# Moving the last sequences' sorting pieces to tiles' heads, and making the tables in finer pieces

**Profile.** How to read it: one execution, slowest core, us unless ns; L and a number is a source line. 1 busy time by engine, 2 the same in 40 slices (tenths; PEclk the granted TensorE clock), 3 DMA queues, 4 the chain that set the end, 5 groups by cost and what they waited for, 6 DMA issues and landing times.

```text
span 1462.8 us, 37274 instructions
## 1 busy us (share of the span) xinstructions
PE 1380.3 (94%) x11022; PEld 1188.6 (81%) x11022; DVE 1099.5 (75%) x4926; ACT 971.9 (66%) x3363; POOL 912.3 (62%) x1797
## 2 busy tenths in 40 slices
PE   6999999999999999999999996997999999999997
PEld 4788887787877878878877774897889999999997
DVE  4778888888888888888888884665776666666665
ACT  3999888888888888888888783342333343333442
POOL 2657677677677776776776765555634444444443
PEclk9999999999999999999999998999999999999999
DMA  8400100101111111111111012121121111111110
GB/s 193 135 28 22 43 24 23 43 23 30 36 23 38 28 23 43 23 23 44 23 28 38 19 31 43 39 35 31 34 39 40 41 35 40 36 28 35 35 36 8
DMA packets 76413, 56.53 MB, mean 39 GB/s; under 512 B 32735, under 2 KB 69954, under 8 KB 76224
## 3 DMA queue, kind: packets, MB, share of 16 engines
q1 hardware_dynamic: 65120, 35.75, 9.6%
q0 software_dynamic: 11104, 18.44, 5.0%
HBM read 37.00 MB, written 19.03 MB: 38 GB/s over the span
## 4 chain that ended last, share of the span: by engine, by line
PE 40%; POOL 32%; DVE 12%; issue 8%; ACT 5%; DMA 1%; DVEq 1%; SPq 0%; POOLq 0%; ACTq 0%
PE bank L927 9%; PE bank L432 7%; POOL vn L1392 6%; PE bank L434 6%; PE bank L433 6%; DVE s_sb L1841 5%; PE bank L915 5%; POOL token_ids L641 4%; PE bank L1579 4%; ACT s_sb L1725 3%; PE bank L1564 3%; POOL rstd L456 1%; POOL hmod L1377 1%; POOL rstd L1369 1%; POOL rrms L1381 1%
## 5 line engine op out<-in xcount | busy, mean ns | idle before, releaser
L1725 ACT ACTIVATE s_sb<-s_sb,smin 128x256 f32<-128x256 f32 (+1 forms) x1024 | 454.2, 454 | 102.9 <-DVE smin L1841 102.3
L1841 DVE CUSTOM_DVE_ANT_0 s_sb<-bank,causal 128x256 f32<-128x256 f32 (+1 forms) x1024 | 297.0, 351 | 19.8 <-PE bank L1564 19.4
L1392 POOL TENSOR_TENSOR vn<-v_sb,rz 128x256 f32<-128x256 f32 x256 | 160.8, 628 | 170.2 <-DVE rz L1832 169.5
L997 ACT ACTIVATE act_sb<-bank 128x512 f32<-128x512 f32 x138 | 82.6, 599 | 212.1 <-PE bank L434 212.0
L774 POOL DMA_INDIRECT out_dram<-y_sb,ids_sb x69 | 75.9, 1100 | 228.3 <-DVE y_sb L1090 217.2
L1564 PE MATMUL bank<-qk_sb 64*128 64x256 f32 (+1 forms) x2048 | 202.2, 337 | 2.2 <-DVE v_sb L1823 2.2
L1725 ACT ACTIVATION_READ_ACCUMULATOR s_sb<-s_sb,smin 128x1 f32 x1024 | 203.5, 199 | 0.0
L1579 PE MATMUL bank<-s_sb,vn 128*64 128x256 f32 (+1 forms) x2048 | 196.3, 334 | 2.1 <-POOL vn L1392 2.1
L432 PE MATMUL bank<-wgu_hi,hT_hi 128*128 (+1 forms) x483 | 182.3, 377 | 14.7 <-DVE y_sb L1088 7.6
L1564 PEld LDWEIGHTS bank<-qk_sb 64*128 64x128 f32 x2048 | 166.1, 187 | 36.8 <-issue 21.2
L927 PE MATMUL bank<-wd,hidT 128*128 (+1 forms) x1518 | 181.3, 275 | 1.1 <-ACT hidT L1002 1.1
(11 more groups left out here) (241 smaller groups left out, 3304.5 us busy)
## 6 DMA issues: line engine op xcount, KB each, us to landing
mod_bc<-mod_table SPq DMA_DIRECT2D x32, 192.0 KB, 3.1
mod_bc<-mod_rows SPq DMA_DIRECT2D x32, 128.0 KB, 3.2
token_rows<-hrow SPq DMA_DIRECT2D x32, 128.0 KB
token_rows<-x_all SPq DMA_DIRECT2D x32, 128.0 KB
token_rows<-mod_bc SPq DMA_DIRECT2D x32, 128.0 KB
stage<-in_L_attn_W_qkv_dram SPq DMA_DIRECT2D x1, 1536.0 KB, 8.1
token_rows<-cw SPq DMA_DIRECT2D x32, 48.0 KB, 1.7
ids_sb<-token_ids,place_sb POOLq DMA_INDIRECT x72, 2.7
```

The source lines that it names most:

```text
L1392: pool.tensor_tensor(vn[:, j % 4].rearrange("p k (h d) -> p k h d", d=DH), v_sb[:, :, j * P:(j + 1) * P].rearrange("p k (h d) -> p k h d", ...
L1725: ins = act.activation(s_sb[:, n, cols], s_sb[:, n, cols], ACT.Exp, bias=smin[:, n, k:k + 1], scale=-1.0, accum_out=zsum[:, j % 4, k, h:h ...
L1841: ins = dve.tensor_tensor_reduce(s_sb[:, n, cols], pS[j % 2 * 2 + h][:, cols], causal[:, cols], 1.0, 3e38, ALU.add, ALU.min, smin[:, n, k: ...
```

**Old kernel.**

| | before |
|---|---|
| median of 3 runs | 1467.1 us (1465.75 to 1467.83) |
| the profiled execution's own time | 1464.77 us |
| its span | 1462.8 us |
| PE busy | 1380.3 us, 94% |
| DVE busy | 1099.5 us, 75% |
| ACT busy | 971.9 us, 66% |
| POOL busy | 912.3 us, 62% |

**Task.**

```python
h = layernorm(x) * (1 + ca) + sa
x = x + ga * attention(h)                  # 16 heads of 64, softmax over the query axis, causal
h = layernorm(x) * (1 + cb) + sb
scores = sigmoid(h @ gate_weight.T)        # 32 experts in 4 groups of 8
sc = scores + gate_bias
group_scores = top_k(sc per group, 2).sum()
gmask = the 2 best groups; topidx = top_k(sc masked to them, 6)
tw = scores[topidx] / (sum + 1e-20) * 0.2
routed = sum over the 6 experts of tw * (silu(h @ w_gate) * (h @ w_up)) @ w_down
shared = (silu(h @ shared_gate) * (h @ shared_up)) @ shared_down
anchor = one of 16 small experts, by topidx[:, 0] // 2
x = x + gb * (routed + shared + 0.1 * anchor)
```

**Change tried.**

- The pieces of the last three sequences on VectorE move from the end of a tile to its head, behind the result, and each into a tile after the one in which GpSimd makes its input. GpSimd's making of the places and its scatter of the indices become two functions, in different tiles for the last sequences. The last pieces of TensorE and ScalarE move by two tiles.
- Both tables are made in 11 pieces in place of 6. The first counts 20 sequences in place of 24, so it covers 34 tiles in place of 42; its pieces go, two to a sequence, into sequences 24 to 29. GpSimd's first gathers, which were two lumps in the last sequence, become five single steps from the 31st sequence on.
- The two groups of a tile lie side by side in the table, and one load of two registers fetches both; VectorE loads those of the next tile in the middle of a tile, where it loaded its own at the head.

Only changed lines are shown where nothing around them is needed.

```diff
@@ -46,7 +46,7 @@
...
-    COUNTED = 24
+    COUNTED = 20
...
@@ -634,7 +634,9 @@
...
-            alone(pool, place_step, base + 5, 9)
+
+        def scatter_ids(pool, s, par):
+            alone(pool, place_step, s * PLACE_STEPS + PLACE_STEPS, 9)
...
@@ -675,57 +677,64 @@
...
+            pairs = table[:, cols, :]
...
+            elif part == 1:
...
-            elif part == 1:
+            elif part == 2:
...
-            elif part == 2:
+            elif part == 3:
...
+            elif part == 4:
+                now = ends[:, 1]
...
-            elif part == 3:
...
+            elif part == 5:
...
-            elif part == 4:
+            elif part == 6:
...
+            elif part == 7:
...
-            else:
+            elif part == 8:
...
-                then(dve.tensor_copy(table[:, 1, cols], w0))
+                then(dve.tensor_copy(pairs[:, :, 1:2], row(w0)))
...
+            elif part == 9:
...
+            else:
...
-                dve.tensor_copy(table[:, 0, cols], w0).then_inc(table_made, 1)
+                dve.tensor_copy(pairs[:, :, 0:1], row(w0)).then_inc(table_made, 1)
...
@@ -733,8 +742,14 @@
...
-        def groups_of(eng, c):
-            return [eng.value_load(table[0:1, i, bass.ds(c, 1)], min_val=0, max_val=N_GROUP - 1) for i in range(2)]
+        def group_registers(eng, name, sets):
+            return [[eng.alloc_register(f"{name}{i}_{r}") for i in range(2)] for r in range(sets)]
+
+        def load_groups(eng, regs, c):
+            eng.reg_load(regs[c % len(regs)], table[0:1, c, :])
+
+        def groups(eng, regs, c):
+            return [eng.snap(r, min_val=0, max_val=N_GROUP - 1) for r in regs[c % len(regs)]]
...
@@ -758,15 +773,15 @@
...
-                for c in range(3):
-                    ids_gather(pool, c, c)
-            else:
+            if step < 3:
+                ids_gather(pool, step, step)
+                return
+            if step == 3:
...
-                for c in range(2):
-                    gather(pool, c, c, 0)
+            gather(pool, step - 3, step - 3, 0)
...
@@ -788,14 +803,14 @@
                 elif c == 3:
                     wants(pool, NB - 3)
                     modulate2(pool, NB - 1, 1)
-                elif c == 4:
+                elif c == 5:
                     weigh(pool, NB - 3, 1)
-                elif c == 5:
-                    scatter_ids(pool, NB - 3, 1)
                 elif c == 6:
                     one_more(pool, NB - 2)
+                    places(pool, NB - 3, 1)
                 elif c == 7:
                     selection(pool, NB - 2)
+                    scatter_ids(pool, NB - 3, 1)
                 elif c == 8:
                     group_scores(pool, NB - 2)
                 elif c == 9:
@@ -805,19 +820,24 @@
...
+                    places(pool, NB - 2, 0)
+                elif c == 12:
...
+                elif c == 13:
...
-                elif c == 12:
...
+                elif c == 14:
...
-                elif c == 13:
+                elif c == 15:
...
-                elif c == 14:
+                elif c == 16:
...
-                elif c == 15:
+                elif c == 17:
+                    places(pool, NB - 1, 1)
+                elif c == 18:
...
-                elif c == 16:
+                elif c == 19:
...
@@ -969,14 +982,14 @@
...
-                load_groups(c + 1, slot + 1)
+                load_groups(pe, regs, c + 1)
...
-                    ga, gb = groups(slot - 1)
+                    ga, gb = groups(pe, regs, c - 1)
...
-            load_groups(0, 0)
+            load_groups(pe, regs, 0)
...
@@ -1092,56 +1105,65 @@
             def routing(c):
                 if c == 0:
                     stats(dve, NB - 1)
+                elif c == 1:
                     sort_groups(dve, NB - 3)
-                elif c == 1:
+                elif c == 2:
                     group_ranks(dve, NB - 3)
-                elif c == 2:
+                elif c == 3:
                     largest(dve, NB - 3)
-                elif c == 3:
+                elif c == 4:
                     pick(dve, NB - 3)
+                elif c == 5:
                     sums_of_picks(dve, NB - 3)
-                elif c == 6:
+                elif c == 7:
                     sigmoids(dve, NB - 2)
-                elif c == 7:
+                elif c == 8:
                     sort_groups(dve, NB - 2)
-                elif c == 8:
+                elif c == 9:
                     group_ranks(dve, NB - 2)
-                elif c == 9:
+                elif c == 10:
                     largest(dve, NB - 2)
-                elif c == 10:
+                elif c == 11:
                     pick(dve, NB - 2)
+                elif c == 12:
                     sums_of_picks(dve, NB - 2)
+                elif c == 13:
                     sigmoids(dve, NB - 1)
-                elif c == 11:
+                elif c == 14:
                     sort_groups(dve, NB - 1)
-                elif c == 12:
+                elif c == 15:
                     group_ranks(dve, NB - 1)
-                elif c == 13:
+                elif c == 16:
                     largest(dve, NB - 1)
-                elif c == 14:
+                elif c == 17:
                     pick(dve, NB - 1)
+                elif c == 18:
                     sums_of_picks(dve, NB - 1)
-                elif 16 <= c < 16 + TABLE_PARTS:
-                    table_part(dve, 1, c - 16)
+                elif 19 <= c < 19 + TABLE_PARTS:
+                    table_part(dve, 1, c - 19)
 
             def tile(c, slot, n):
                 ring = slot % 2
-                if c in (0, FULL):
-                    dve.wait_ge(table_made, 2 if c else 1)
-                ga, gb = groups_of(dve, c)
+                ga, gb = groups(dve, regs, c)
                 if not below(c, 2):
                     result(c - 2, (slot - 2) % RING)
+                routing(c)
                 product(c, 0)
                 weighted(c, slot, ring, 0, ga)
                 shared_product(c, ring)
                 if not below(c, 1):
                     turned(c - 1)
+                if c + 1 == FULL:
+                    dve.wait_ge(table_made, 2)
+                load_groups(dve, regs, c + 1)
                 product(c, 1)
                 anchors(c, slot, ring, ga, gb)
                 input_low(c + 1, 1 - ring)
                 weighted(c, slot, ring, 1, gb)
-                routing(c)
-
+
+            regs = group_registers(dve, "dve_group", 2)
+            dve.wait_ge(table_made, 1)
+            load_groups(dve, regs, 0)
             dve.memset(hid[:, :, 10 * P:11 * P], 0.0).then_inc(hid_padded, 1)
             dve.wait_ge(hid_padded, 1)
             input_low(0, 0)
@@ -1468,13 +1490,14 @@
...
+                        places(pool, b - 3, 1 - par)
...
-                    if is_last(b) and u in (1, 2):
-                        first_gathers(pool, u - 1)
+                    if 0 <= (b - NB + 2) * QUADS + u < 5:
+                        first_gathers(pool, (b - NB + 2) * QUADS + u)
...
@@ -1910,8 +1933,9 @@
...
-                    if u % 2 and COUNTED + 4 <= b < COUNTED + 4 + TABLE_PARTS // 2:
-                        table_part(dve, 0, (b - COUNTED - 4) * 2 + u // 2)
+                    part = (b - COUNTED - 4) * 2 + u // 2
+                    if u % 2 and 0 <= part < TABLE_PARTS:
+                        table_part(dve, 0, part)
...
```

More of the change, by code:

```diff
@@ L164, in adaln_block_kernel @@
         table_sb = sb("table_sb", [P, BUCKETS * NTILE])
-        bucket = sb("bucket", [P, LIST - min(FULL, LIST - FULL)])
-        work = sb("work", [P, 2, LIST - min(FULL, LIST - FULL)])
+        bucket = sb("bucket", [P, max(FULL, LIST - FULL)])
+        work = sb("work", [P, 2, max(FULL, LIST - FULL)])
         iota_c = sb("iota_c", [P, LIST])
         iota_p = sb("iota_p", [P, 1])
-        table = sb("table", [P, 2, LIST], U32)
+        table = sb("table", [P, LIST, 2], U32)
         rows_of = sb("rows_of", [P, LIST], U32)
@@ L618, in places_out, with places @@
             act.activation(ahead[:].rearrange("p k n -> p (k n)"), src[:, 0:KT * BUCKETS], ACT.Copy).then_inc(ahead_done, 1)
-        def scatter_ids(pool, s, par):
+        def places(pool, s, par):
             base = s * PLACE_STEPS
@@ L651, in totals_out @@
             act.activation(totals_sb[:], src[:, TOTALS], ACT.Copy).then_inc(totals_out_done, 1)
-        TABLE_PARTS = 6
+        TABLE_PARTS = 11
         table_steps = [0]
@@ L941, in down @@
                 one(10, wd[:, WT, :], stop=True).then_inc(down_done, 1)
[L943 to L950, removed]
+            regs = group_registers(pe, "pe_group", 3)
             def tile(c, slot, n):
-                ga, gb = groups(slot)
+                ga, gb = groups(pe, regs, c)
                 ring = slot % 2
@@ L987, in ffn_tensor @@
             pe.wait_ge(y_step, last)
-            ga, gb = groups(last)
+            ga, gb = groups(pe, regs, last)
             down(last, ga, gb)
@@ L1020, in tile @@
```

(2 more changed lines are left out.)

**After the run.** New time over old: 0.983, so faster.

| | before | after |
|---|---|---|
| median of 4 runs each | 1466.74 us (1465.75 to 1467.83) | 1441.66 us (1440.66 to 1443.23) |
| ratio | | 0.983, 95% interval 0.9813 to 0.9847 |
| span of the profiled execution | 1462.8 us | 1438.9 us |
| PE busy | 1380.3 us, 94% | 1374.4 us, 96% |
| DVE busy | 1099.5 us | 1097.0 us |

What follows compares the result with a forecast made beforehand. TensorE was taken to set the pace of the last 69 tiles. Gains of 10 us idle, 2 us clock, 2 us loads and earlier tiles, and 1 us attention gave 1467.1 - 15 = 1452 us, range 1445 to 1460 us.

Steps and rivals of the forecast that it cites:

- TensorE sets the pace in the quiet tiles, and the loss lies before 1096 us: Feed-forward stage from about 904 us: undisturbed tile 7.58 us on TensorE; 18.7 us lost over 64 tiles, nearly all before 1096 us.
- The largest piece is VectorE's wait of 5.48 us for the group scores behind a scatter of indices: At a tile's end VectorE waits 5.48 us for GpSimd; its late result then leaves TensorE idle 5.09 us.
- The sorting pieces go behind the result, so that the waits go: VectorE's pieces behind the result, one tile after GpSimd's: this wait, smaller ones and the slow clock after them should go.
- The paired loads take a stall from the head: Paired register loads issued in mid-tile remove a stall at the tile's head; 2 us counted from loads and earlier tiles.
- the sum of the gains, 14 us for the tiles and 1 us for the attention stage: Feed-forward tiles: 10 us of idle, 2 us of clock, 2 us from loads and earlier tiles; attention stage 1 us.
- loads and earlier tiles: Feed-forward stage: 2 us of gain counted from the register loads and earlier tiles, part of the 14 us.
- The discount for a late GpSimd: Around the two tiles with index scatters: a late GpSimd listed as not recovered, with no size of its own.
- "1 us" for the attention stage: Attention stage: same table work and first gathers only spread thinner, 20 sequences' worth instead of 24, given 1 us of gain.
- The other side, VectorE too slow in every tile: Mid-tile loads and head pieces make VectorE set every tile: 0.3 us in 69 tiles, about 1474 us; slower given 0.05.

**Why the forecast had the side right and the size wrong.**

**The main cause of the gain: VectorE no longer sets the pace of the first 21 tiles.** TensorE needs 7.57 us for a tile, VectorE's own work takes 5.5 us, so 2.1 us were free for the pieces of the last sequences' choice of experts. Before, into these 2.1 us had to go the wait for what GpSimd made in the same tile (up to 5.5 us), the piece (0.3 to 2.3 us), and two register loads, with up to 1.4 us of bare waiting behind a piece. The first 21 intervals between results (from result 0, the first tile's, to result 21) took 181.0 us where 21 quiet tiles take 159.1 us; now they take 162.1 us, and that is 18.9 of the 23.9 us by which the traced span is shorter. No one of the parts is the cause alone: added to the kernel before, the new loads alone gave 11 us, the lag of one tile alone 11 us, the lag with the loads 14 us, the lag with the place at the tile's head 16 us (each with some 2.4 us to either side). The lag means that VectorE's piece runs one tile later, with its input made a tile ahead. Without the early first table, the change gave 20 us. What lifts 14 and 16 us to 20 us is not shown by a run of its own; the rows point at GpSimd's scatters of indices, which the change moves into tiles of their own.

**"TensorE sets the pace in the quiet tiles, and the loss lies before 1096 us": right.** Between result 21 and the last full tile nothing was gained (349.2 us where it was 348.4 us).

**"The largest piece is VectorE's wait of 5.48 us for the group scores behind a scatter of indices": right as a mechanism, and a small part of the gain.** Moving the scores ahead of that scatter, with all else as before, gave 4 us (1461.18 us against 1465.24 us of the kernel before). The rest was spread as 0.3 to 2.2 us over most of the tiles with a piece.

**"The sorting pieces go behind the result, so that the waits go": one half of it did the work.** The forecast named the place behind the result and the lag of one tile together. With the pieces back at the ends of their tiles the changed kernel took 1441.95 us, the same. The lag took the waits for GpSimd away (with the lag alone none is left; with the lag and the heads one of 2.6 us stands behind a scatter of indices), and the place at the head is one of two ways to hide the register loads.

**"The paired loads take a stall from the head", put at 2 us together with the earlier tiles: mis-sized when alone, and not needed at the end.** Alone they gave 11 us; taken out of the changed kernel they changed nothing (1442.09 us). With the pieces at the heads the loads follow the last product, where VectorE would wait for TensorE anyway. With the loads in mid-tile the pieces can stand at the end. One of the two is enough.

**The step that failed: the sum of the gains, 14 us for the tiles and 1 us for the attention stage.** In its stretch from 946 to 1096 us the forecast counted 12 us: 10 of the 12.0 us of idle and 2 of the 3.3 us of slow clock. It held the rest back for the stage's start, part of the clock and a late GpSimd around the two scatters of indices. Almost nothing of it stayed: the stretch now has 0.7 us of idle and a clock of 1.00. Between the result at 946.96 us and the one 18 tiles later the same 1004 matmuls took 155.4 us before and take 139.0 us now, a gain of 16.4 us. Of that, 12.0 us are idle (12.7 us, now 0.7) and some 3.1 us are clock (0.98, now 1.00); the last 1.3 us are not assigned.

The 2 us for "loads and earlier tiles" were mis-sized too: 2.4 us came back from result 0 to that result, and 1.5 us between the last residual addition of the attention stage and result 0. The discount for a late GpSimd was wrong because the change moves those calls apart. With the old calls, the lag and the heads the kernel still had two tiles of 9.1 and 9.6 us there, where the change has 7.75 us at most; this was not tried by itself.

**"1 us" for the attention stage: it was 3.** From the first residual addition to the last the stage took 3.1 us less. With the first table again counted over 24 sequences, its pieces taken two at a time and the first gathers in two lumps, the changed kernel took 1445.1 us instead of 1441.66 us, and the stage was 2.9 us longer. So the early, finer table with its single gathers is the cause. VectorE's coarse pieces had cost 3.5 us in three sequences where the finer ones cost 1.2 us in six; the forecast took that work as only spread thinner. How much of the 3 us belongs to the gathers is open: TensorE's wait of 3.1 us for GpSimd's codes behind the first lump is gone, but one of 2.6 us stands a sequence earlier.

**The other side, VectorE too slow in every tile: did not come.** VectorE waits for TensorE some 0.6 us ahead of each late result, as before.

**Left open.** In two of the first tiles the intervals are still 8.5 and 8.7 us (947.96 - 939.47 and 956.65 - 947.96), and the kernel before has 8.5 and 9.0 us there. They hold 2.0 of the 3.1 us still lost. The timeline of ScalarE of the changed kernel there:

```profile
948.32 1.28 ACT L498 ACT_TABLE_LOAD   x1 [3.05 <-DVE y_sb L1101]
949.61 0.28 ACT L498 ACTIVATE sig<-bank 128x128 f32<-128x128 f32 x1
949.91 1.28 ACT L1010 ACT_TABLE_LOAD   x1
951.20 0.60 ACT L1010 ACTIVATE act_sb<-bank 128x512 f32<-128x512 f32 x1
```

The exponential of the last two sequences' logits takes two loads of activation tables, 1.28 us each, in front of the tile's own activation, for which VectorE waits 3.3 us. The first load starts only when the result of the tile is there, for which ScalarE waits 3.05 us; the code asks for that wait. No run changed that, so it is read from these rows only.

**What to carry to other kernels.**

Measure a disturbed stretch by the intervals between one recurring instruction, less the quiet interval, and set the idle and the clock of the same stretch beside it (here 19.1 us against 12.7 and 3.1 us). Before holding back a part of what is lost, name the wait that would stay. When pieces are spread over a pipelined loop, count for each engine what is free in a turn, and place a piece so that its input was made a whole turn ahead; a wait for an engine that itself waits for this one closes a loop. The register loads cost nothing where the engine would have waited anyway, and up to 1.4 us behind extra work.

**What the runs showed of the hardware.**

- Where the kernel before has a pair of single-register loads on VectorE behind a piece, VectorE did nothing for up to 1.4 us and the profile names no releaser (15 times, 16.6 us in all, 12 of them over 1.0 us); with one paired load in mid-tile and all else as before, no such idle stands ahead of the results. Four results come 0.20 us behind a piece, released by it. Whether the pairing or the place does it was not tried.
- The quiet tile is 7.59 us in all three kernels that count 20 sequences and 7.57 us in all seven that count 24, with as many matmuls on TensorE: 349.23 against 348.37 us for 46 tiles (348.90 us with the pieces at the ends). The cause was not tried.
- A gather of a tile's rows is on GpSimd's record for 1.0 us, while the chain of waits of the kernel before has one that landed 6.67 us after its start (`1059.43 6.67 DMA rec<-token_rows,ids_sb`). The Trainium skill says in Perfetto Trace Analysis, DMA Instruction — SWDGE (GPSIMD), that the recorded end is when the last DSP has generated its descriptors and not when the data has moved; the trace agrees in that the data lands 5.6 us after the recorded end.
- TensorE's granted clock in 946 to 1028 us was 0.96 before and 1.00 after. Behind the idle of 5.09 us before, products that otherwise take 0.39 us took 0.63 us each until 1024.4 us; the granted clock of 1020 to 1025 us is 0.51, which is the lower of its two levels (1.2 GHz).
